# A pipelined four-layer cross-attention kernel: four loop iterations chained without barriers, with counting semaphores and a new loop order

## The edit

Iterations are now built in chains: the four fill iterations, four loop iterations (the loop runs 7 times), and the four drain iterations. One barrier, which clears the semaphores, stands at the end of each chain. Inside a chain the semaphores count on: `up` counts what has been signalled as the program is built, and `nth` adds what had been counted when the iteration began. What the barrier ordered is now ordered by waits: `left` waits until all that earlier iterations signalled on a semaphore has come, `was` waits for a named event of the iteration before, `behind` makes an engine's list wait for its own last signal. The last waits for transfers (at `LAST`) are made in a chain's last iteration only. The `prob` ring goes on from layer 1 to layer 2 and over iterations (`ring`), the two `rowmax` halves alternate across layers, and the loop's `PLACES` are laid out anew. The tables of the fill and the drain stay as they are.

```diff
+RING = -2 * USTEPS % PROBS or PROBS
+CHAIN = 4
...
     "loop": {
         "sync": {
+            "local": (
+                [0],
+                [-2.29]),
...
-            "local": (
-                [0],
-                [2.4]),
...
+def ring(L, u):
+
+    return (u + USTEPS * (L - 1)) % PROBS
...
+            def up(name, by):
+
+                s = sem(name)
+                counted[s.num] = counted.get(s.num, 0) + by
+                ended["now"] = (s, counted[s.num])
+                return s, by
...
+            def left(eng, name, short=0):
+
+                s = sem(name)
+                if begun.get(s.num, 0) > short:
+                    eng.wait_ge(s, begun[s.num] - short)
+
+            def was(eng, stream, name, n):
+
+                if stream in before.get("batches", ()):
+                    eng.wait_ge(*before["nth"](name, n))
...
+            def behind(eng, engine):
+
+                if engine in before:
+                    eng.wait_ge(*before[engine])
...
+                def local():
+                    b = batches["local"]
+                    yield 0
+                    was(sp, "local", "out0_out", 1)
+                    was(sp, "local", "pooled", 1)
+                    was(sp, "keys2", "k2", 3)
+                    sp.dma_start(x0[:], a["x"][b]).then_inc(*up("x0_in", 16))
...
+                    if L == 1 and c == 0:
+                        left(pe, f"k1_stacked{g}")
+                        left(pe, f"max1_stacked{g}")
...
-                                      prob[u % PROBS][:, j * T:(j + 1) * T], start=(c == 0), stop=(c == NC - 1),
...
+                                  prob[ring(L, u)][:, j * T:(j + 1) * T], start=(c == 0), stop=(c == NC - 1),
...
+            @block.scalar
+            def _(act):
+                behind(act, "scalar")
...
+        def chain(*iterations):
+
+            with nc.Block() as block:
+                for n, (kind, batches) in enumerate(iterations):
+                    iteration(block, kind, batches, n == len(iterations) - 1)
+            counted.clear()
+            ended.clear()
             used = [s.num for s in sems.values()]
             nc.all_engine_barrier(sems_to_clear=range(min(used), max(used) + 1))
 
-
-        for start in range(PRE):
-            iteration(f"fill{start}", {stream: start - lag for stream, lag in LAGS.items() if lag <= start})
-        with nc.Fori(PRE, B, hint_back_edge=True) as b:
-            iteration("loop", {stream: b - lag for stream, lag in LAGS.items()})
-        for end in range(1, PRE + 1):
-            iteration(f"drain{end}", {stream: B - 1 + end - lag for stream, lag in LAGS.items() if lag >= end})
+        chain(*[(f"fill{start}", {stream: start - lag for stream, lag in LAGS.items() if lag <= start}) for start in range(PRE)])
+        with nc.Fori(0, (B - PRE) // CHAIN, hint_back_edge=True) as r:
+            chain(*[("loop", {stream: r * CHAIN + (PRE + n - lag) for stream, lag in LAGS.items()}) for n in range(CHAIN)])
+        chain(*[(f"drain{end}", {stream: B - 1 + end - lag for stream, lag in LAGS.items() if lag >= end}) for end in range(1, PRE + 1)])
```

More of the change, by code:

```diff
@@ L1345, in _, with iteration @@
                     nc.gpsimd.memset(v_aug[L][:], 1.0).then_inc(ones_set, 1)
-        def iteration(kind, batches):
+        counted = {}
+        ended = {}
+        def iteration(block, kind, batches, closing):
             uses = {b: [(name, i) for name, n, _, stream in table if stream in batches for i in range(n)]
@@ L1386, in bank_free @@
                 if n >= 0:
-                    before, k = order[n]
-                    eng.wait_ge(*nth(before + "_out", k + 1))
+                    ahead, k = order[n]
+                    eng.wait_ge(*nth(ahead + "_out", k + 1))
+                elif before.get("uses", {}).get(BANK_OF[name]):
+                    ahead, k = before["uses"][BANK_OF[name]][-1]
+                    eng.wait_ge(*before["nth"](ahead + "_out", k + 1))
             def other(eng, stream, name, n):
@@ L1461, in prep1, with stacks1 @@
                         sp.wait_ge(*nth("k1_parked", 48))
-                    def stacks1():
-                        for g in range(4):
-                            yield 77.7 + 11.4 * g
-                            sp.wait_ge(*nth("k1_parked", 48))
-                            other(sp, "cross2", "score2", NC * (g + 1))
-                            if "cross2" not in batches:
-                                other(sp, "cross1", "score1", NC * (g + 1))
-                            stack_keys(1, g)
+                def stacks1():
+                    for g in range(4):
+                        yield 77.7 + 11.4 * g
+                        sp.wait_ge(*nth("k1_parked", 48))
+                        other(sp, "cross2", "score2", NC * (g + 1))
+                        if "cross2" not in batches:
+                            other(sp, "cross1", "score1", NC * (g + 1))
+                        stack_keys(1, g)
+                    if closing:
                         yield LAST
@@ L1496, in keys2, with cross1 @@
-                    def keys2():
-                        yield 105
-                        for g in range(4):
-                            other(sp, "stacks2", f"k2_stacked{g}", KSTACKED)
-                        park_keys(2)
+                def cross1():
+                    b = batches["cross1"]
+                    yield 14
+                    other(sp, "local", "pool", 1)
+                    was(sp, "keys2", "k2", 3)
+                    sp.dma_start(ctxT["cross1"][:], a["ctxT"][b]).then_inc(*up("ctxT_cross1_in", 16))
@@ new lines, in maxima2, with final @@
+                def maxima2():
+                    for g, (_, a1) in enumerate(GROUP_TILES):
+                        yield M2_TICK * (3 * a1 - 1) + 5.5
+                        stack_maxima(2, g)
+                def final():
+                    b = batches["final"]
+                    yield 0.3
+                    was(sp, "values2", "v2", 3)
+                    was(sp, "final", "out3", 1)
+                    sp.dma_start(ctxT["final"][:], a["ctxT"][b]).then_inc(*up("ctxT_final_in", 16))
+                    sp.dma_start(ctxN[:, 0:NFULL, :], a["ctx_main"][b]).then_inc(*up("ctxN_in", 16))
+                    sp.dma_start(ctxN[0:TAIL, NFULL, :], a["ctx_tail"][b]).then_inc(*up("ctxN_in", 16))
+                    yield 37
+                    sp.wait_ge(*nth("out3_out", 1))
+                    sp.dma_start(a["out"][b], y[:]).then_inc(*up("stored", 16))
+                    if closing:
@@ new lines, in local @@
+                            last = mm(bank("score0", g)[0:T, i * 2 * KEYS0:(i + 1) * 2 * KEYS0], qT0[:, p, :],
+                                      kbd0[:, p].rearrange("p j k -> p (j k)"), start=True, stop=True)
+                        last.then_inc(*up("score0", 1))
+                    for g in range(4):
+                        yield 40 + 2 * g
+                        pe.wait_ge(*nth("prob0", g + 1))
+                        bank_free(pe, "probT0", g)
+                        for i in range(4):
+                            last = nc.tensor.transpose(bank("probT0", g)[0:KEYS0, i * T:(i + 1) * T], sm[:, 4 * g + i, :],
+                                                       ident[0:T, 0:T])
+                        last.then_inc(*up("probT0", 1))
@@ new lines, in local @@
+                    pe.wait_ge(*nth("val0_out", 2))
+                    for n in range(2):
+                        yield 48 + 2 * n
+                        pe.wait_ge(*nth("probT0_out", 2 * n + 2))
+                        bank_free(pe, "oT0", n)
+                        for i in range(8):
+                            h = 8 * n + i
+                            j, k = h % 2, i // 2
+                            last = mm(bank("oT0", n)[64 * j:64 * j + 64, k * T:(k + 1) * T], val0[:, h * DH0:(h + 1) * DH0],
+                                      probT[0:KEYS0, h, :], start=True, stop=True)
+                        last.then_inc(*up("oT0", 1))
@@ new lines, in local @@
+                    yield 57
+                    pe.wait_ge(*nth("oT0_out", 2))
+                    bank_free(pe, "out0")
+                    for p in range(PAIRS):
+                        last = mm(bank("out0")[0:T, 0:D], oT0[:, p, :], w_out0[:, p, :], start=(p == 0), stop=(p == PAIRS - 1))
+                    last.then_inc(*up("out0", 1))
+                    yield 62
+                    transpose("fx0", xs["local"][:], D, T, *normed_at("xs_ff"))
+                    for n, name in enumerate(("ffa", "ffg")):
+                        yield 64 + 2 * n
+                        pe.wait_ge(*nth("fx0_out", 1))
+                        bank_free(pe, name)
+                        for t in range(FF0_TILES):
+                            at = (n * FF0_TILES + t) * FF0
+                            last = mm(bank(name)[0:FF0, t * T:(t + 1) * T], w_ff1[:, at:at + FF0], hT["local"][:], start=True, stop=True)
+                        last.then_inc(*up(name, 1))
```

(322 more changed lines are left out.)

1519 lines of the change are left out of this document (606 added, 913 removed), and 143 rows, old and new, of tables.

## The program it belongs to

```python
x = _L0_xattn_ref(x, ctx, ...)        # local attention in segments of 64, 16 heads of 64, pooled memory tokens, gated FF
x = _L1_xattn_ref(x, ctx, ctx, ...)   # cross attention to ctx, 16 heads of 8, layer norm
x = _L2_xattn_ref(x, ctx, ...)        # self attention, cross attention to ctx (16 heads of 8), gated FF
x = _L3_xattn_ref(x, ctx)             # softmax(x @ ctx^T) @ ctx, added to x

# the two cross attentions, the bulk of the work
att = softmax(einsum('bhqd,bhkd->bhqk', q, k) * scale)
out = einsum('bhqk,bhkd->bhqd', att, v)
```

## Baseline

| what | value |
|---|---|
| time, median of 3 runs | 3973.16 us (3956.94 to 3977.08) |
| the profiled execution's own time | 3958.8 us |
| span of the profile | 3954.6 us, 117477 instructions |
| TensorE matmul busy | 3635.4 us (92%) |
| VectorE busy | 3031.7 us (77%) |
| ScalarE busy | 2330.0 us (59%) |
| GpSimd busy | 1310.0 us (33%) |
| mean granted TensorE clock | 0.961 |
| DMA | 385.96 MB, mean 98 GB/s; instruction fetch 6.26 MB |

### Its profile

How to read it: one execution, slowest core, us unless ns; L and a number is a source line. 1 busy time by engine, 2 the same in 40 slices (tenths; PEclk the granted TensorE clock), 3 DMA queues, 4 the chain that set the end, 5 groups by cost and what they waited for, 6 DMA issues and landing times. The chain is left out here.

```text
span 3954.6 us, 117477 instructions
## 1 busy us (share of the span) xinstructions
PE 3635.4 (92%) x45824; PEld 2648.3 (67%) x45824; DVE 3031.7 (77%) x7110; ACT 2330.0 (59%) x5089; POOL 1310.0 (33%) x1898
## 2 busy tenths in 40 slices
PE   4789999999999999999999999999999999999987
PEld 3566776767676666676666777666767666667654
DVE  2678788777888777788787878777778877787753
ACT  0356666666666656666666656566666666666663
POOL 2433333333333333334333334333333333333210
PEclk9999999999999999999999999999999999999997
DMA  2343333443333343433433433343333344343332
GB/s 71 76 99 106 99 88 97 114 103 99 103 84 102 109 114 88 111 86 100 107 108 98 110 98 88 98 113 101 101 100 87 98 114 114 88 115 88 97 84 48
DMA packets 229109, 385.96 MB, mean 98 GB/s; under 512 B 120310, under 2 KB 129384, under 8 KB 228444
## 3 DMA queue, kind: packets, MB, share of 16 engines
q1 hardware_dynamic: 228700, 379.48, 36.3%
HBM read 301.58 MB, written 77.53 MB: 96 GB/s over the span
## 5 line engine op out<-in xcount | busy, mean ns | idle before, releaser
L1928 ACT ACTIVATE prob<-unit 128x400 f32<-128x400 f32 x3072 | 1429.2, 502 | 697.6 <-PE unit L1612 573.4
L2117 DVE TENSOR_REDUCE mx<-rowmax 128x1 f32<-128x481 f32 (+3 forms) x2496 | 1545.8, 648 | 148.2 <-PE rowmax L1581 140.1
L1612 PE MATMUL unit<-q_stack,k_stack 128*128 128x200 bf16 x6144 | 933.9, 255 | 106.9 <-PEq L2451 75.1
L1581 PE MATMUL rowmax<-khi,q_rows 128*128 128x481 bf16 (+3 forms) x2496 | 841.8, 374 | 86.2 <-DVE mx L2117 54.1
L1612 PEld LDWEIGHTS unit<-q_stack,k_stack 128*128 128x128 bf16 x6144 | 539.0, 100 | 454.0 <-issue 191.1
L1627 PE MATMUL pv_acc<-prob,v_aug 128*9 128x100 f32 x24576 | 683.7, 255 | 6.2 <-issue 4.2
L1627 PEld LDWEIGHTS pv_acc<-prob,v_aug 128*9 128x9 f32 x24576 | 508.3, 92 | 208.9 <-issue 125.0
L1581 PEld LDWEIGHTS rowmax<-khi,q_rows 128*128 128x128 bf16 (+1 forms) x2496 | 240.1, 101 | 290.3 <-DVE mx L2117 147.2
L2370 POOL TENSOR_TENSOR kf<-kf,khi 128x481 f32<-128x481 f32 (+1 forms) x192 | 211.8, 1103 | 376.5 <-ACT kf L1896 373.4
L2374 POOL TENSOR_TENSOR klo<-kf,kmid 128x481 bf16<-128x481 f32 (+1 forms) x192 | 211.7, 1103 | 15.4
L2398 POOL TENSOR_TENSOR kbd<-rope_a,rope_b 64x101 f32<-64x101 f32 x512 | 203.0, 396 | 40.1
(11 more groups left out here) (198 smaller groups left out, 6011.6 us busy)
## 6 DMA issues: line engine op xcount, KB each, us to landing
k_stack<-k_parts SPq DMA_DIRECT2D x1536, 90.2 KB, 3.3
ctxT<-in_ctxT SPq DMA_DIRECT2D x160, 722.0 KB, 5.4
k_parts<-khi SPq DMA_DIRECT2D x64, 361.0 KB, 2.6
k_parts<-kmid SPq DMA_DIRECT2D x64, 361.0 KB, 3.3
k_parts<-klo SPq DMA_DIRECT2D x64, 361.0 KB, 3.6
ctxN<-in_ctx_main SPq DMA_DIRECT2D x32, 704.0 KB
q_stack<-q_parts SPq DMA_DIRECT2D x768, 12.5 KB
q_stack<-mrow SPq DMA_DIRECT2D x128, 0.8 KB
```

The lines of the kernel that those rows point to most:

```text
L1581: mm(rowmax[0:w, n % 2, 0:cw], flat[:, t * P:t * P + w], kpart[L, "hi"][:, at:at + cw], start=True, stop=True).then_inc(sem(f"max{L}_score ...
L1612: last = mm(unit[:, u % 2, i * 2 * T:(i + 1) * 2 * T], k_stack[:, p, at:at + P], qs[:, 2 * p * T:2 * (p + 1) * T], start=True, stop=True)
L1928: nc.scalar.activation(prob[u % PROBS][:], unit[:, u % 2, 0:GROUP * T], ACT.Exp, scale=scale).then_inc(sem(f"prob{L}"), 1)
L2117: v.tensor_reduce(mx[L][0:w, t, s:s + 1], rowmax[0:w, n % 2, 0:K_CUTS[s][1]], AX.X, ALU.max).then_inc(sem(f"max{L}_read"), 1)
```

## On the chip

The edit saved 3.5% of the run time.

| | before | after |
|---|---|---|
| median | 3971.35 us (3956.94 to 3977.08) | 3832.20 us (3829.97 to 3833.17) |
| ratio, 95% interval | | 0.9654 [0.9628, 0.9680] |
| span of the profile | 3954.6 us | 3831.4 us |
| mean granted TensorE clock | 0.961 | 0.979 |

The kernel became 3.5% faster. The profiled executions differ by 123.2 us. By the barriers' times in the two traces the fill is 6.9 us shorter (362.3 to 355.4), the 28 loop iterations 112 us (3290.1 to 3178.1) and the drain 4.3 us (302.2 to 297.9).

The account below looks back on a forecast made before the run. TensorE was taken as the fullest engine, 111.5 of 118.4 us in a steady iteration. Savings of 116 us at 21 loop boundaries and 12 us in fill and drain, 128 us from 3973, gave 3845 us, between 3790 and 3905.

Parts of the forecast that it names:

- The term for fill and drain: At six boundaries in fill and drain, only the barrier's 2.0 us of TensorE standstill goes: 12 us.
- The first term: At 21 loop boundaries, TensorE regains 2.0 us of barrier standstill and 3.5 us of head idling: 5.5 us each, 116 us.
- the middle of the iteration as full: In the iteration's middle, TensorE is busy 92.6 of 93 us; no gain was counted there.
- The way to the other side: New wait in an in-order queue, SyncE's above all, delays the next batch: 1.5 us per iteration, 42 us, about 4015; slower 0.05.

## Afterwards

### Why the prediction was right in the sum and wrong in two of its terms

**The main cause.** The barriers' going is the largest part of the gain, and it works where two iterations meet. With the new order and a barrier put back after every iteration the kernel took 3940.9 us, 0.6% less than before; chained by fours it takes 3832.2 us, 3.5% less. By these ratios the 21 barriers are worth some 114 us, 5.4 us each; with the old order they were worth 72 us, 3.4 us each (3940.5 us with a barrier after each iteration, 3868.3 us chained). Take the seam of two iterations as the stretch of TensorE's work from the last transposition of row maxima to the transposition of the next batch's first normalised queries, and the body as all the rest. A seam with a barrier takes the new order 10.5 or 11.5 us in turn, one without 6.2 us, for the same list of matmuls. Of the 4.4 us by which the shorter kind is longer, 2.7 are the barrier's own stand and 1.6 are the tail ahead of it at half clock. Over the whole profiled execution the kernel with the barriers put back has TensorE busy 88 us longer for the same 45824 matmuls (3679.3 against 3590.9) and idle 32 us longer.

**The direction, and the sum.** The forecast was 128 us less, 3845 us, by removed standstill and recovered idle time at 21 inner boundaries of the loop (116 us) and six of fill and drain (12 us). The profiled executions differ by 123 us: 112 in the loop, 11 in fill and drain. The term for fill and drain, 2.0 us for each of six barriers, holds as it was. But the 123 us aren't idle time alone: TensorE idles 79 us less and is busy 44.5 us less.

**The first term was oversized.** It took 5.5 us of TensorE's idle time at each boundary: 2.0 of the barrier and 3.5 of the 4.5 us that TensorE idles at the head of an iteration. In an iteration inside a chain the barrier's 2.0 us are gone, but the head still idles 2.7 us of 12.6, so 1.8 us came back there and not 3.5, and the middle idles 0.6 us where it was 0.4. All in all TensorE idles 3.3 us in such an iteration and 6.8 in one before, 3.5 us and not 5.5, which makes 73 us for 21. What is left of the standing has other causes than the barrier: at every seam inside a chain TensorE waits up to 1.2 us for ScalarE's first exponentials, and behind it 0.6 us on average for the queries that VectorE makes.

**A term was missing: the clock.** The prediction named the granted clock of 0.73 in the tail and put no price on it. At half clock the eight value matmuls of the tail took 1.96 us, at full clock 1.08. Before, the loop had 39 spells at half clock, 195 us in all; after, eight, 48 us. About half of that time before lay in the seams (3.5 us each) and the other half behind them, at the start of the next body (3.6 us). It is a gain beside the recovered idle time: the same matmuls keep TensorE busy for 44.5 us less. By the idle time of the whole kernel the forecast was 49 us too large (128 against 79), and the missing term is 44.5 us the other way. That the sum came within 5 us is luck. So is it that a barrier put back in the new order costs 5.4 us, close to the forecast's 5.5 a boundary: most of it is busy time at the lower clock. The Trainium skill, TensorE: Matmul & The Clock Gate, What's actually happening, says that the clock of the array is set by how busy it has lately been. The traces agree in part. With the new order the kernel with a barrier after each iteration (TensorE idle for 139 us of the loop) and the chained one in which the second cross attention waits for all buffers of the first at once (141 us) have 52 and 42 such spells, the changed kernel itself (110 us) 8. But the kernel before, idle for 177 us of its loop, has 39, so the sum of idle time alone doesn't decide.

**What the order and the relaxed waits add.** The prediction took the middle of the iteration as full and counted no gain there, and its idle time gave none: it is 0.6 us after and 0.4 before. The body, which begins some 2 us into the head, became 1.76 us shorter in each of 28 iterations, 49 us, and by the idle time and the clock that gain lies in its first 20 us. The new order has it whether barriers stand or not: 106.8 us with them, 106.5 without, against 107.6 with the old order chained. Under the new order it needs the relaxed waits between the two cross attentions, taken one by one and no longer all at once: with waits for all at once put back, and one weighted-sum group moved up as they require, the body grew by 1.8 us, ScalarE stood 2.46 us for the last weighted-sum matmuls of layer 1, TensorE idled 1.6 us there, and the kernel took 3922.3 us, 2.5% more than the changed kernel by the ratios. What the moved group alone costs is not told apart. In the old order the same relaxed waits brought nothing that the loop's iterations show (108.1 us against 108.2).

**The way to the other side didn't come.** A new wait that holds a stage back would have cost 1.5 us an iteration. In a chain the longest wait of TensorE at the seam is 1.2 us, for ScalarE's exponentials, and none that shows there is on a signal of the iteration before.

**The order and the chain need each other.** With barriers the new order gains 1.4 us in the body and loses 1.3 in the seam against the old order with the same waits (10.8 us against 9.5), and the two took 3940.9 and 3940.5 us. Without barriers the old order took 3868.3 us, a ratio of 0.9761, the new one 0.9654. Which entries of the new table make its body shorter stays open: the one stall of the old order that looked like it (2.54 us of ScalarE per iteration in layer 2) was taken away by moving a matmul group up, and the kernel got slower, 3890.7 us, since TensorE was full there and the wait only changed its name.

The Trainium skill, Perfetto Trace Analysis, Optimization Strategy, says that where a kernel has regimes with different fullest engines, interleaving those regimes may help. The traces agree: the tail with VectorE at 3.4 of 12.7 us became one with 8.3 of 12.7, and the iteration shrank from 117.5 us to 112.7 inside a chain.

### What to carry to other kernels

Price a barrier in a pipelined loop by the whole stretch from the last full work ahead of it to the first full work behind it, at the clock it runs at, and not by the barrier's wait line: here 4.4 us against 2.7 with a barrier after every iteration. Give the clock a term of its own: for the same matmuls TensorE was busy 44.5 us less. Where an engine has idled before, look up in the trace what it waits for next: of 4.5 us at the head of an iteration 1.8 came back. Removing a wait of an engine that isn't the fullest can make the kernel slower, and that shows only when the change is run alone. An order laid out for overlap should be judged only with the overlap in place: with barriers it was worth nothing.

### What the runs showed of the hardware

A stall in the middle of an iteration went with a lower granted clock at its end: with waits for all uses of the buffers put back between the layers, TensorE's 15 us ahead of the seam were as full as in after (14.91 of 14.91 and 15.08 of 15.08), and yet the seam ran at 0.78 and not at 1.00. Inside the chains of that kernel no single wait of TensorE in the iteration ahead of a spell was longer than 0.69 us. What decides when the clock falls was not isolated; in chains of 14, spells of half clock came inside chains at seams, or right behind seams, of the same kind as those of after that had none. Building the chain had no visible price in instruction loads: the two instruction queues moved 6.48 MB before and 7.67 MB after, and the iterations inside chains of 4 and of 14 have the same body, 106.5 us.
